# Graph attention over a dense adjacency on one Trainium2 core: the owner matrix on ScalarE, the adjacency in loads of 4096 columns

## The chip, the core and the metric

The kernel runs on one core of a Trainium2 chip. The engines are PE (TensorE), DVE (VectorE), ACT (ScalarE), POOL (GpSimd) and SP (SyncE), and 16 DMA engines move data between HBM and the core's own memory. The metric is the device time of one execution in microseconds (us); the median of the runs shown counts. Lower is better.

## What is computed

One graph attention layer over 8192 nodes with 128 features and 4 heads, on top of a layer norm and a relu, and added to the input:

```python
h = jnp.maximum(_layernorm(x, axis=-1), 0.0)
wh = jnp.matmul(h, weight).reshape(n, H, 32)
logit_parent = jnp.einsum('nhf,hf->nh', wh, a_src)
logit_child = jnp.einsum('nhf,hf->nh', wh, a_dst)
e = leaky_relu(logit_parent[:, None, :] + logit_child[None, :, :], 0.2)
att = jnp.where(adj[..., None] > 0, e, -9e15)
att = softmax(att, axis=1)
out = x + jnp.einsum('njh,jhf->nhf', att, wh).reshape(n, -1)
```

`adj` is 8192 x 8192 in f32, 268 MB, with an entry set with probability 0.000488, about four in a row. Everything else is small beside it: `x` and the output have 4.2 MB each.

## The kernel before

The kernel turns each row of `adj` into a short list of its set columns, and attends over lists. A row tile is 128 rows; there are 64.

**The table.** In a prologue DVE and ACT normalise `x`, PE projects it, and SP stores a table of 8192 rows of 132 numbers (128 features and the child logit of each head) in HBM.

**The adjacency.** SP's queue loads each tile in four chunks of 2048 columns (`load_tile`, L403 to L410), 1 MB each, into `adj_ring`, which has eight such slots: two tiles. A partition's share of a chunk is one contiguous run of 8 KB. Each slot has a semaphore of its own (`adj_landed`). SP issues a chunk's load once the chunk that the slot held two tiles earlier has been read: `signs_taken` for chunks 0 and 2, which ACT reads, `edges_by_vector` for chunks 1 and 3, which DVE reads. SP issues in order, so a load that waits holds up all behind it.

**From chunks to lists.** ACT makes a 0/1 copy in bf16 of chunks 0 and 2 in two instructions each (`take_sign` L556, then `keep_positive` L562), DVE of chunks 1 and 3 in one (`convert` L753). PE packs the eight groups of 1024 columns into words (`pack` L1269), DVE finds the largest words with MAX8 (`find_words` L795), takes them apart into single edges (L800 to L814), counts those past the fifth (`count_surplus` L818, written to `surplus`) and computes gather indices. POOL fetches five table rows per row of the tile (L508).

**The shared column.** Edges past the fifth share one more gathered column: the surplus edges of all 128 rows are laid one after another over the 128 places. PE sums the counts before each row (`sum_begin` L1278), ACT copies the sum to `begin` (`keep_begin` L602). DVE then makes the matrix `to_edge`, which says which row owns which place, in two instructions: `compare_ends` L860 writes place - surplus < begin to `ends_after`, and `make_to_edge` L865 writes (place >= begin) times that. PE sends the row's edges to their places with it (`record_edges` L1284), ACT keeps the record (`keep_record` L606), and one step later DVE picks out what it needs for the next gather (`take_surplus` L828, which waits for the record). PE uses `to_edge` again three steps later to send the shares (`send_shares` L1297).

**Attention.** DVE computes logits, ACT their exponentials (L615), DVE shares (L918 to L927) and products (L944, L948), PE sums them into the output tile, ACT copies it out (L619).

**What sets the order.** All engines run the same step for each tile, each through its own hand-written order (`every_step`, L371). In one step DVE converts tile t, finds the lists of t-2 (`LISTED`), takes the surplus of t-3, attends to t-5 and ACT copies out t-6. DVE starts a step with L872, L878, L828 and L795; ACT starts it with the sign of chunk 0. The first steps are written out, the rest is a loop. After the last step some 45 us of attention and output follow.

Of the kernel before, what the change touches and what calls it, by code (L numbers as in the profile page):

```python
# [39 lines left out]
def gat_kernel(nc: bass.Bass, x: bass.AP, adj: bass.AP, weight: bass.AP, att: bass.AP, out: bass.AP):  # L40
# [24 lines left out]
    assert WORDS == 1 << POS_BITS and D == P and POS_BITS + BITS < 24  # L65
    VECTOR_CHUNKS = (1, 3)
# [34 lines left out]
    with ExitStack() as ctx:  # L101
# [14 lines left out]
        place_one = sb("place_one", [P, P], F32)  # L116
        before = sb("before", [P, P], F32)
# [46 lines left out]
        ends_after = work[0][:, FETCHED + 3, :]  # L164
# [59 lines left out]
        adj_landed = [sem(f"adj_landed{s}") for s in range(2 * CHUNKS)]  # L224
# [45 lines left out]
        ends_compared = sem("ends_compared")  # L270
# [96 lines left out]

        def is_tile(t):
            return not isinstance(t, int) or 0 <= t < TILES

        def every_step(eng, step):  # L371

            for i in range(2):
                for r in range(LISTS):
                    step(i, r)
            with eng.Fori(2, TILES // LISTS) as i:
                for r in range(LISTS):
                    step(i, r)
            for r in range(LISTED):
                step(TILES // LISTS, r)  # L380
# [10 lines left out]
        def _(sp):  # L391
# [8 lines left out]
            def load_tile(turn, a, chunks=range(CHUNKS)):  # L400
                t, b = turn * TURN + a, a % 2
                for q in chunks:
                    s = b * CHUNKS + q  # L403

                    if is_early(t - 2) or q in VECTOR_CHUNKS:
                        wait(sp, edges_by_vector, by_vector(t - 2, q))
                    else:
                        wait(sp, signs_taken, by_scalar(t - 2, q))
                    sp.dma_start(adj_ring[:, s:s + 1, :], adj_rows[:, one(turn), a, q * CHUNK:(q + 1) * CHUNK]) \
                        .then_inc(adj_landed[s], 16)  # L410
# [16 lines left out]
            with sp.Fori(1, BITS) as turn:  # L427
                for a in range(TURN):
                    load_tile(turn, a)
            first = 0  # L430
# [105 lines left out]
        def _(act):  # L536
# [14 lines left out]
            def take_sign(t, b, before, q):  # L551

                act.wait_ge(adj_landed[b * CHUNKS + q], 16 * before + 16)
# [49 lines left out]

            def keep_record(t, k):
# [17 lines left out]
            def step(i, r):  # L622
# [5 lines left out]
                for q in SCALAR_CHUNKS:  # L628
                    if converting:
                        take_sign(now, nk % 2, 2 * n + nk // 2, q)  # L630
                        keep_positive(now, nk % 2, q)
                    if q == SCALAR_CHUNKS[0] and is_tile(attended):
                        exponentials(attended, ak % 2)
                    if q == SCALAR_CHUNKS[0] and is_tile(listed):
                        keep_begin(listed, fk % 2)
# [41 lines left out]
        def _(dve):  # L677
# [17 lines left out]
            for b in range(2):  # L695
                nc.vector.memset(taken[b], 0.0).then_inc(orders_made, 1)

# [48 lines left out]
            def convert(t, b, before, chunks):  # L746

                for q in chunks:
                    s = b * CHUNKS + q
                    dve.wait_ge(adj_landed[s], 16 * before + 16)  # L750
# [202 lines left out]
            def step(i, r):  # L953
# [55 lines left out]
                if finding:  # L1009
                    compare_ends(listed, fb)  # L1010
                if attending:
                    pick_shares(attended, ak)
                if finding:
                    make_to_edge(listed, fb, fk)
# [414 lines left out]
```

## Time and profile before

| | us |
|---|---|
| median of 3 runs | 763.75 (763.28 to 764.99) |
| profiled execution | 763.64 |
| its span on the core | 761.8 |
| DMA queue q1 (SP's): packets, MB, share of 16 engines | 41010, 281.36, 89.7% |
| DVE / ACT / PE / POOL busy, share of the span | 88 / 72 / 72 / 59% |

The profiled execution took 763.64 us and its span is 761.8, so 1.8 us lie around the span; it is within 0.1 us of the median. A window of the trace gives the busy time of each engine, the DMA share and the rate. The DMA share is the sum of packet times over the time of 16 engines; it can pass 1, since an engine's packets overlap at their ends.

### The profile page before, as it was taken

What the parts mean: (1) busy time and instruction counts of PE and PEld (TensorE: products, weight loads), DVE (VectorE), ACT (ScalarE), POOL (GpSimd) and SP (SyncE); (2) the same over time, 40 slices, a digit from 0 to 9 for tenths busy, and PEclk for the clock granted to TensorE, in tenths of its full rate; (3) what the DMA queues carried; (4) which work ended last, traced back from release to release, by engine and by line L of the source; (5) the groups of instructions that cost most, each with busy time, mean ns of one, the idle gap of its engine ahead of it and who ended that gap; (6) DMA issues with size and microseconds to landing.
All of it is one profiled execution on the core that took longest, in us unless ns stands there. A gap on an engine that the chain in (4) does not pass through costs nothing.

```text
span 761.8 us, 12725 instructions
## 1 busy us (share of the span) xinstructions
PE 550.3 (72%) x2710; PEld 364.1 (48%) x2757; DVE 670.7 (88%) x2682; ACT 550.0 (72%) x663; POOL 449.5 (59%) x397
## 2 busy tenths in 40 slices
PE   1886778768766776778677877786777767877765
PEld 1762345445445445535544544454544553554455
DVE  8957899888988898989898898899888988899884
ACT  2858887777877777777777687777877777778600
POOL 3003887666666576666666566656665776667661
PEclk9998698887988898898798798888889889879877
DMA  8999999999999999999999999999999999999821
GB/s 319 426 425 424 413 409 411 413 416 414 414 416 415 415 415 415 414 416 414 414 416 416 416 412 416 415 413 416 416 415 415 416 414 416 414 414 415 345 63 23
DMA packets 53315, 299.09 MB, mean 393 GB/s; under 512 B 11071, under 2 KB 12735, under 8 KB 20530
## 3 DMA queue, kind: packets, MB, share of 16 engines
q1 hardware_dynamic: 41010, 281.36, 89.7%
q0 software_dynamic: 12288, 17.55, 6.6%
q8 instruction: 5, 0.08, 0.0%
q14 instruction: 12, 0.10, 0.0%
HBM read 298.78 MB, written 8.52 MB: 403 GB/s over the span
## 4 chain that ended last, share of the span: by engine, by line
DMA 62%; DVE 15%; PE 13%; issue 4%; ACT 4%; POOL 1%; SPq 0%; DVEq 0%; ACTq 0%; POOLq 0%
DMA adj_ring<-in_adj_dram 61%; DVE edge L753 5%; PE words L1269 4%; PE summed L1307 3%; ACT edge L556 2%; DVE stats L711 2%; PE words L1258 1%; DVE found L795 1%; DVE work L742 1%; DMA x_all<-in_x_dram 1%; ACT edge L562 1%; PE words L1231 1%; PE small L1291 1%; PE summed L1308 1%; PE summed L1304 1%
## 5 line engine op out<-in xcount | busy, mean ns | idle before, releaser
L508 POOL DMA_INDIRECT near_all<-table,index x320 | 364.2, 1138 | 158.1 <-issue 157.8
L556 ACT ACTIVATE edge<-adj_ring 128x2048 bf16<-128x2048 f32 x124 | 236.6, 1908 | 58.7 <-DMA adj_ring<-in_adj_dram 53.6
L1269 PE MATMUL words<-edge,eye_bits 128*128 128x512 bf16 x978 | 260.7, 403 | 5.4 <-issue 3.4
L562 ACT ACTIVATE edge<-edge 128x2048 bf16<-128x2048 bf16 x124 | 236.9, 1910 | 3.9
L753 DVE TENSOR_SCALAR edge<-adj_ring 128x2048 bf16<-128x2048 f32 x132 | 167.5, 1270 | 44.7 <-DMA adj_ring<-in_adj_dram 44.7
L1269 PEld LDWEIGHTS words<-edge,eye_bits 128*128 128x128 bf16 x1024 | 101.2, 113 | 128.9 <-issue 43.2
L514 POOL DMA_INDIRECT near_all<-table,index x64 | 78.4, 1225 | 138.0 <-issue 112.1
L1291 PE MATMUL small<-child_more,work 128*128 128x44 f32 x128 | 30.0, 327 | 155.8 <-DVE work L878 155.8
L1307 PE MATMUL summed<-work,eye 128*128 128x128 f32 x640 | 123.5, 364 | 2.2 <-DVE work L948 2.2
L1307 PEld LDWEIGHTS summed<-work,eye 128*128 128x128 f32 x640 | 115.7, 274 | 2.7 <-DVE work L948 2.7
L1291 PEld LDWEIGHTS small<-child_more,work 128*128 128x128 f32 x128 | 23.4, 228 | 160.2 <-DVE child_more L872 160.0
L795 DVE MAX8 found<-words 128x8 int32<-128x256 f32 x256 | 90.6, 412 | 4.6 <-PE words L1269 4.6
L1258 PE MATMUL words<-pos_row,pos_weight 64*128 64x512 bf16 x128 | 52.3, 500 | 0.7 <-ACT parent L575 0.7
L602 ACT ACTIVATE found<-small 128x1 f32<-128x1 f32 x64 | 10.9, 171 | 57.3 <-PE small L1278 57.3
L944 DVE TENSOR_TENSOR work<-near_all,share 128x640 f32<-128x640 f32 x64 | 51.8, 810 | 0.0
L615 ACT ACTIVATE expd<-logit 128x64 f32<-128x64 f32 x64 | 16.3, 256 | 47.0 <-DVE logit L913 47.0
L1278 PEld LDWEIGHTS small<-found,before 128*128 128x128 f32 x128 | 24.4, 203 | 36.4 <-DVE used L818 27.4
L1304 PE MATMUL summed<-x_all,eye 128*128 (+1 forms) x128 | 37.7, 385 | 0.0
L1308 PE MATMUL summed<-work 128*128 128x128 f32 x128 | 35.0, 369 | 0.0
L1278 PE MATMUL small<-found,before 128*128 128x1 f32 x128 | 20.5, 229 | 18.3 <-DVE used L818 18.3
L1297 PEld LDWEIGHTS small<-share,work 128*128 128x128 f32 x128 | 23.3, 195 | 16.3 <-DVE share L927 9.8
L1308 PEld LDWEIGHTS summed<-work 128*128 128x128 f32 x128 | 30.2, 290 | 0.0
(103 smaller groups left out, 761.5 us busy)
## 6 DMA issues: line engine op xcount, KB each, us to landing
adj_ring<-in_adj_dram SPq DMA_DIRECT2D x256, 1024.0 KB, 19.4
near_all<-table,index POOLq DMA_INDIRECT x384, 5.6
table<-near_all SPq DMA_DIRECT2D x4, 1056.0 KB, 11.8
x_all<-in_x_dram SPq DMA_DIRECT2D x4, 1024.0 KB, 11.0
out_dram<-x_all SPq DMA_DIRECT2D x3, 1024.0 KB, 16.4
out_dram<-x_all SPq DMA_DIRECT2D x1, 512.0 KB, 23.0
out_dram<-x_all SPq DMA_DIRECT2D x1, 256.0 KB, 2.1
out_dram<-x_all SPq DMA_DIRECT2D x4, 64.0 KB, 1.6
```

Source lines behind the costliest of these rows:

```text
L508: pool.indirect_dma_start(near[k][:, s, :], None, table, bass.IndirectOffsetOnAxis(ap=index[k][:, s:s + 1].bitcast(U32), axis=0), bounds_c ...
L514: pool.indirect_dma_start(near[of][:, OWN, :], None, table, bass.IndirectOffsetOnAxis(ap=index[k][:, SLOTS:DECODED].bitcast(U32), axis=0), ...
L556: nc.scalar.activation(edge[b][:, q * CHUNK:(q + 1) * CHUNK], adj_ring[:, b * CHUNKS + q, :], ACT.Sign) \
L562: nc.scalar.activation(edge[b][:, q * CHUNK:(q + 1) * CHUNK], edge[b][:, q * CHUNK:(q + 1) * CHUNK], ACT.Relu).then_inc(edges_by_scalar, 1)
L753: nc.vector.tensor_scalar(edge[b][:, q * CHUNK:(q + 1) * CHUNK], adj_ring[:, s, :], 0.0, None, ALU.is_gt).then_inc(edges_by_vector, 1)
L795: done = nc.vector.max(words_found[b][:, 8 * f:8 * f + 8], words[b][:, f * QUARTER:(f + 1) * QUARTER])
L944: nc.vector.tensor_tensor(product[b][:, 0:OWN, :].rearrange("p s (h f) -> p s h f", h=H), near[k][:, 0:OWN, 0:D].rearrange("p s (h f) -> p ...
L1258: nc.tensor.matmul(words[b][:, h * BANK:(h + 1) * BANK], pos_weight[:], pos_row[:, h * BANK:(h + 1) * BANK], start=True, stop=False)
L1269: done = nc.tensor.matmul(words[b][:, h * BANK:(h + 1) * BANK], eye_bits[:, c, :], edge[b][:, at:at + BANK], start=False, stop=(c == BITS ...
L1291: nc.tensor.matmul(child_back[k % 2], to_row[k], child_more[k % 2][:].rearrange("p s h -> p (s h)"), start=True, stop=True).then_inc(child ...
L1307: nc.tensor.matmul(summed[b][:, 0:D], eye[:], product[b][:, s, :], start=False, stop=False)
L1308: nc.tensor.matmul(summed[b][:, 0:D], to_row[k], product[b][:, OWN, :], start=False, stop=True) \
```

## The change

**Loads.** A load now brings 4096 columns, 2 MB, one contiguous run of 16 KB per partition. `adj_ring` keeps its size and its layout: it is four halves instead of eight chunks, and each half has a semaphore. A half is asked for once both of its old chunks have been read: SP waits for ACT's sign of the even chunk and for DVE's conversion of the odd one. The second half of the last tile still comes as two chunks, the last with a semaphore of its own (`last_landed`).

**The owner matrix.** `compare_ends` and `make_to_edge` leave DVE. ACT computes, from the middle of the row's interval, begin + surplus/2, the distance of each place's middle to it, and the sign of surplus - 2 x distance, and clips it at zero: four instructions in place of two. `place_half` (place + 0.5) is made once in the prologue. On ACT the sign of chunk 2 now stands ahead of `keep_begin`, and the owner matrix stands ahead of `keep_positive` of chunk 2.

**The loop** ends one turn earlier and its last turn is written out, for ACT, DVE, PE and SP alike.

```diff
+            def load_half(turn, a, h):
                 t, b = turn * TURN + a, a % 2
+                s = b * HALVES + h
+                if not is_early(t - 2):
+                    wait_apart(sp, signs_taken, by_scalar(t - 2, h * HALF))
+                wait(sp, edges_by_vector, by_vector(t - 2, h * HALF + 1))
+                if is_last(t) and h == HALVES - 1:
+                    parts, landed = 1, (adj_landed[s], last_landed)
+                else:
+                    parts, landed = HALF, (adj_landed[s],)
+                for c, signal in enumerate(landed):
+                    q = h * HALF + c
+                    sp.dma_start(adj_ring[:, b * CHUNKS + q:b * CHUNKS + q + parts, :].rearrange("p c j -> p (c j)"),
+                                 adj_rows[:, one(turn), a, q * CHUNK:(q + parts) * CHUNK].squeeze(1)).then_inc(signal, 16)
...
             for k in range(PIECES):
                 if k in (1, 2):
-                    load_tile(0, 2, range(2 * k - 2, 2 * k))
+                    load_half(0, 2, k - 1)
...
+            def make_to_edge(t, b, k):
+
+                act.wait_ge(begin_kept, t + 1)
+                nc.scalar.activation(middle[:], surplus[b], ACT.Identity, bias=begin[b], scale=0.5) \
+                    .then_inc(middle_made, 1)
+                act.wait_ge(middle_made, t + 1)
+                nc.scalar.activation(gap, place_half[:], ACT.Abs, bias=middle[:], scale=-1.0).then_inc(gap_made, 1)
+                act.wait_ge(gap_made, t + 1)
+                nc.scalar.activation(gap, gap, ACT.Sign, bias=surplus[b], scale=-2.0).then_inc(gap_signed, 1)
+                wait(act, share_returned, t - LISTS + 1)
+                act.wait_ge(gap_signed, t + 1)
+                nc.scalar.activation(to_edge[k], gap, ACT.Relu).then_inc(to_edge_made, 1)
...
-            def compare_ends(t, b):
-
-                dve.wait_ge(begin_kept, t + 1)
-                nc.vector.tensor_scalar(ends_after, place[:], surplus[b], begin[b], ALU.subtract, ALU.is_lt) \
-                    .then_inc(ends_compared, 1)
-
-            def make_to_edge(t, b, k):
-                dve.wait_ge(ends_compared, t + 1)
-                nc.vector.scalar_tensor_tensor(to_edge[k], place[:], begin[b], ends_after, ALU.is_ge, ALU.mult) \
-                    .then_inc(to_edge_made, 1)
```

**ACT, one full step.** Before, from the sign of chunk 0 on (`small` to `found` is `begin`; `edge_sent_over` is PE's `record_edges`):

```order
L556 ACTIVATE edge<-adj_ring 128x2048 [waits words_packed,adj_landed4]
L562 ACTIVATE edge<-edge 128x2048 [waits signs_taken]
L615 ACTIVATE expd<-logit 128x64 [waits logit_shifted]
L602 ACTIVATE found<-small 128x1 [waits begin_summed]
L556 ACTIVATE edge<-adj_ring 128x2048 [waits adj_landed6]
L562 ACTIVATE edge<-edge 128x2048 [waits signs_taken]
L606 ACTIVATE edge_record<-small 128x14 [waits edge_sent_over]
L610 ACTIVATE list_ends<-found 128x7 [waits top_final]
L619 ACTIVATE x_all<-summed 128x128 [waits tile_summed]
```

Now (L585 and L591 are the sign and the clip of a chunk, L657 the exponentials, L631 `begin`, L648 the record; `work` holds `gap` and `to_edge`):

```order
L585 ACTIVATE edge<-adj_ring 128x2048 [waits words_packed,adj_landed2]
L591 ACTIVATE edge<-edge 128x2048 [waits signs_taken]
L657 ACTIVATE expd<-logit 128x64 [waits logit_shifted]
L585 ACTIVATE edge<-adj_ring 128x2048 [waits adj_landed3]
L631 ACTIVATE found<-small 128x1 [waits begin_summed]
L636 ACTIVATE middle<-found 128x1 [waits begin_kept]
L639 ACTIVATE work<-place_half,middle 128x128 [waits middle_made]
L641 ACTIVATE work<-work,found 128x128 [waits gap_made]
L644 ACTIVATE work<-work 128x128 [waits gap_signed,share_returned]
L591 ACTIVATE edge<-edge 128x2048 [waits signs_taken]
L648 ACTIVATE edge_record<-small 128x14 [waits edge_sent_over]
```

The sign of chunk 2 has moved ahead of `begin`, and four instructions that wait for each other stand between it and its clip.

**DVE, the middle of a step.** Before, from the shares to the second conversion:

```order
L927 TENSOR_TENSOR share<-expd,exp_inv 128x64 [waits exp_inverted]
L753 TENSOR_SCALAR edge<-adj_ring 128x2048 [waits words_packed,adj_landed5]
L860 TENSOR_SCALAR work<-place,found 128x128 [waits begin_kept]
L932 SCALAR_TENSOR_TENSOR share_more<-slot_of,edge_record,small 128x44 [waits share_returned]
L865 SCALAR_TENSOR_TENSOR work<-place,found,work 128x128 [waits ends_compared]
L938 TENSOR_REDUCE share_edge<-share_more 128x4 [waits share_picked]
L753 TENSOR_SCALAR edge<-adj_ring 128x2048 [waits adj_landed7]
```

Now:

```order
L962 TENSOR_TENSOR share<-expd,exp_inv 128x64 [waits exp_inverted]
L800 TENSOR_SCALAR edge<-adj_ring 128x2048 [waits words_packed,adj_landed2]
L967 SCALAR_TENSOR_TENSOR share_more<-slot_of,edge_record,small 128x44 [waits share_returned]
L973 TENSOR_REDUCE share_edge<-share_more 128x4 [waits share_picked]
L800 TENSOR_SCALAR edge<-adj_ring 128x2048 [waits adj_landed3]
```

The two instructions of the owner matrix are gone from between the conversions, and `adj_landed` now counts halves, so both even and odd chunks of a half wait for the same landing.

## Rows read from the trace of the kernel before

**Rows 1.** The page: span, busy time of each engine, DMA by slice and queue.

```profile
span 761.8 us, 12725 instructions
PE 550.3 (72%) x2710; PEld 364.1 (48%) x2757; DVE 670.7 (88%) x2682; ACT 550.0 (72%) x663; POOL 449.5 (59%) x397
...
DMA  8999999999999999999999999999999999999821
...
q1 hardware_dynamic: 41010, 281.36, 89.7%
q0 software_dynamic: 12288, 17.55, 6.6%
```

**Rows 2.** Windows: us, busy time of PE, PEld, DVE, ACT, POOL; clock; DMA share; GB/s.

```profile
8.00:16.00 8.00, 0.38 (x2) 0.41 (x3) 6.95 (x38) 1.48 (x4) 0.00 (x0) 1.00 1.03 421
18.00:26.00 8.00, 7.37 (x50) 6.69 (x49) 7.54 (x38) 6.71 (x22) 0.00 (x0) 1.00 1.02 431
120.00:700.00 580.00, 429.45 (x2102) 280.65 (x2140) 522.67 (x2081) 445.51 (x484) 369.78 (x322) 0.85 1.02 415
```

**Rows 3.** Source view of the loads of x, and the time from issue to landing.

```profile
L396 SPq DMA_DIRECT2D x_all<-in_x_dram x4: 426/508/1034, 1.7 to 3.2; - x4
...
DMA to landing us min/median/max: 7.8/11.0/14.0
```

**Rows 4.** Source view of the first adjacency load.

```profile
L409 SPq DMA_DIRECT2D adj_ring<-in_adj_dram x1: 620/620/620, 4.3 to 4.3; - x1
...
DMA to landing us min/median/max: 15.3/15.3/15.3
```

**Rows 5.** Source view of the eighth adjacency load.

```profile
L409 SPq DMA_DIRECT2D adj_ring<-in_adj_dram x1: 1221/1221/1221, 11.8 to 11.8; - x1
...
DMA to landing us min/median/max: 24.8/24.8/24.8
```

**Rows 6.** Source view, adjacency loads issued between 200 and 650 us.

```profile
DMA to landing us min/median/max: 17.1/19.5/20.6
```

**Rows 7.** Timeline of ACT, one step: start, length, operation, idle before it.

```profile
310.79 1.91 ACT L556 ACTIVATE edge<-adj_ring 128x2048 bf16<-128x2048 f32 x1 [0.78 <-DMA adj_ring<-in_adj_dram]
...
315.37 0.26 ACT L615 ACTIVATE expd<-logit 128x64 f32<-128x64 f32 x1 [0.73 <-DVE logit L913]
317.79 0.17 ACT L602 ACTIVATE found<-small 128x1 f32<-128x1 f32 x1 [2.16 <-PE small L1278]
```

**Rows 8.** Timeline of DVE, the same step.

```profile
311.08 0.22 DVE L828 SCALAR_TENSOR_TENSOR chosen<-slot_of,edge_record 128x11 f32<-128x11 f32 x1
```

**Rows 9.** Groups by line and shape: busy, mean ns, idle before and its releaser.

```profile
L860 DVE TENSOR_SCALAR work<-place,found 128x128 f32<-128x128 f32 x64 | 23.0, 360 | 4.8 <-ACT found L602 4.8
L865 DVE SCALAR_TENSOR_TENSOR work<-place,found,work 128x128 f32<-128x128 f32 x64 | 22.1, 346 | 0.1
L619 ACT ACTIVATE x_all<-summed 128x128 f32 x56 | 15.0, 267 | 0.0
L547 ACT ACTIVATE work<-x_all,shift,rstd 128x128 f32<-128x128 f32 x24 | 11.0, 504 | 4.7 <-DVE shift L734 4.7
```

**Rows 10.** Timeline of SP's queue at the loads of the fifth tile.

```profile
58.99 0.36 SPq L409 DMA_DIRECT2D adj_ring<-in_adj_dram  x1
...
63.58 0.34 SPq L409 DMA_DIRECT2D adj_ring<-in_adj_dram  x1
```

**Rows 11.** Source view of the last table store before them, issued at 52.6 us.

```profile
L420 SPq DMA_DIRECT2D table<-near_all x1: 395/395/395, 52.6 to 52.6; - x1
...
DMA to landing us min/median/max: 14.9/14.9/14.9
```

**Rows 12.** Timeline of DVE and ACT after the last landing.

```profile
720.25 1.43 DVE L753 TENSOR_SCALAR edge<-adj_ring 128x2048 bf16<-128x2048 f32 x1 [0.97 <-DMA adj_ring<-in_adj_dram]
...
722.90 0.22 DVE L828 SCALAR_TENSOR_TENSOR chosen<-slot_of,edge_record 128x11 f32<-128x11 f32 x1
...
731.28 0.18 ACT L606 ACTIVATE edge_record<-small 128x14 f32<-128x14 f32 x1 [2.72 <-PE small L1284]
```

More of the change, by code:

```diff
@@ L223, in gat_kernel @@
         weights_landed = sem("weights_landed")
-        adj_landed = [sem(f"adj_landed{s}") for s in range(2 * CHUNKS)]
+        adj_landed = [sem(f"adj_landed{s}") for s in range(2 * HALVES)]
+        last_landed = sem("last_landed")
         eye_zero = sem("eye_zero")
@@ L375, in every_step @@
                     step(i, r)
-            with eng.Fori(2, TILES // LISTS) as i:
+            with eng.Fori(2, TILES // LISTS - 1) as i:
                 for r in range(LISTS):
                     step(i, r)
+            for r in range(LISTS):
+                step(TILES // LISTS - 1, r)
             for r in range(LISTED):
@@ L398, in _, with load_tile @@
                     .then_inc(x_landed[k], 16)
-            def load_tile(turn, a, chunks=range(CHUNKS)):
+            def load_half(turn, a, h):
                 t, b = turn * TURN + a, a % 2
[L402 to L410, printed above, removed]
+                s = b * HALVES + h
[4 more added lines that the diff above has]
+                    parts, landed = 1, (adj_landed[s], last_landed)
+                else:
+                    parts, landed = HALF, (adj_landed[s],)
[3 more added lines that the diff above has]
+                                 adj_rows[:, one(turn), a, q * CHUNK:(q + parts) * CHUNK].squeeze(1)).then_inc(signal, 16)
+            def load_tile(turn, a):
+                for h in range(HALVES):
+                    load_half(turn, a, h)
             load_tile(0, 0)
@@ L426, in _ @@
                 load_tile(0, a)
-            with sp.Fori(1, BITS) as turn:
+            with sp.Fori(1, BITS - 1) as turn:
                 for a in range(TURN):
                     load_tile(turn, a)
+            for a in range(TURN):
+                load_tile(BITS - 1, a)
             first = 0
@@ L551, in take_sign @@
             def take_sign(t, b, before, q):
-                act.wait_ge(adj_landed[b * CHUNKS + q], 16 * before + 16)
+                wait_landed(act, t, b, before, q)
                 if q == SCALAR_CHUNKS[0]:
@@ L627, in step @@
                 converting = is_tile(now) and not (isinstance(now, int) and now < 2)
[L628 to L635, printed above, removed]
+                if converting:
+                    take_sign(now, nk % 2, 2 * n + nk // 2, SCALAR_CHUNKS[0])
+                    keep_positive(now, nk % 2, SCALAR_CHUNKS[0])
+                if is_tile(attended):
+                    exponentials(attended, ak % 2)
+                if converting:
+                    take_sign(now, nk % 2, 2 * n + nk // 2, SCALAR_CHUNKS[1])
+                if is_tile(listed):
+                    keep_begin(listed, fk % 2)
+                    make_to_edge(listed, fk % 2, fk)
+                if converting:
+                    keep_positive(now, nk % 2, SCALAR_CHUNKS[1])
                 if is_tile(listed):
```

25 lines of the change are left out of this document (17 added, 8 removed).

## The prediction

> **What bounds the kernel now.** I read the page first, then windows of the trace, then the landings of single loads, and last the timelines of one step and of the end. On the page DVE is the busiest engine with 88%, which would make it the suspect; but the DMA line is at nine tenths from the second slice to the 36th [rows 1]. The windows settle it: from 120 to 700 us the DMA share is 1.02 and the rate 415 GB/s, while DVE is busy for 522.67 of 580 us (90%) and ACT for 445.51 (77%) [rows 2]. A tile brings 4.19 MB of adjacency and 17.55 / 64 = 0.27 MB of gathers, 4.47 MB, so at 415 GB/s a step takes 10.77 us. The reader is to see that the engines wait for landings (ACT idles 0.78 us ahead of a sign [rows 7]) and that the queue is never short: a load lands 17.1 to 20.6 us after its issue, about seven loads' worth [rows 6]. So the time is three parts: a DMA stretch until the last landing, given by bytes, rate and the work per packet; and a tail of 41.6 us from the last conversion's start at 720.25 to the end at 761.8 [rows 12, 1]. DVE time saved in the stretch is worth nothing by itself.
>
> **Part 1, the larger loads: work per packet.** The adjacency's bytes stay, its packets (8 KB, a partition's run) become half as many: 8 per DMA engine and MB load before, 256 x 8 = 2048; now 127 x 8 + 2 x 8 = 1032; 1016 fewer. What is one worth? Three readings. (a) The four loads of x have 4 KB runs, 16 packets per engine and MB: landed from 1.7 + 7.8 = 9.5 to 3.2 + 14.0 = 17.2, 2.57 us each [rows 3]. The first eight adjacency loads land from 4.3 + 15.3 = 19.6 to 11.8 + 24.8 = 36.6, 17.0 / 7 = 2.43 us each [rows 4, 5]. Eight packets fewer gave 0.14 us, 17 ns each; carried on, 1016 x 17 = 17.3 us. (b) The page's two queues give two equations for time per packet and per MB: 41010 p + 281.36 s = 0.897 x 761.8 x 16 = 10934 us and 12288 p + 17.55 s = 0.066 x 761.8 x 16 = 804 us [rows 1]; p = 12.6 ns. Times 1016: 12.8 us. (c) The share of 1.02 says that some 2% of a packet of 0.3 us, 6 ns, already lies over the next one and costs no time [rows 2]; that leaves 6 ns, 6.6 us. The lower end is zero, or below: 431 GB/s is the highest rate of any full stretch of such loads [rows 2], and no row shows a run of 16 KB on this queue. I take 5 ns, near (c) but on the side of zero, because going from 4 to 8 KB raised the rate only from 421 to 431 [rows 2]: **-5.1 us**, ends 0 and -17.3.
>
> The Trainium skill (DMA: Bandwidth & Descriptors, Where 436 GB/s comes from) puts the ceiling at 435.2 GB/s. By that, 1 MB takes at least 2.409 us against the 2.43 measured, and halving such an overhead would give 2.7 us in all. The same page (Anatomy of one DMA) gives each DMA about 2 us of fixed cost, by which 127 loads fewer would save far more; here the trace disagrees, since loads in a row land 2.43 us apart and the fixed part is under the others.
>
> **Part 1, the coarser ring: when a load is asked for.** A half is asked for only when both chunks are read. In steady state DVE and ACT run some 3.5 to 7 us behind a half's landing (below), and the four halves go round in two steps, 21.5 us, so a load is asked for 14 us or more ahead of its landing, over 2.5 loads of 5.4 us. That hides the edit. Where the cover is thin is the start. The fifth tile's first chunk is asked for at 58.99, after ACT's sign, and its second at 63.58, after DVE's conversion [rows 10]. Now both go at about 63.6. What is queued ahead of them ends with the table store that lands at 52.6 + 14.9 = 67.5 [rows 11]; by bytes (x, sixteen loads and four table stores of 1.08 MB, 25.3 MB, at the 421 to 431 GB/s of [rows 2] from about 4 us on) the engines run dry near 64 or 65, and a new load needs a little over a microsecond to start. I put **+0.6 us**, ends 0 and 1.5. In the steps after it the second half follows 1.3 us behind the first and the queue fills, since a step without attention takes less than the DMA's step.
>
> **Part 2, the owner matrix.** DVE loses 360 + 346 ns [rows 9], less 0.1 of overlap, 0.6 us in each step: nothing in the stretch, for DVE then only waits longer for what lands. ACT gains four dependent instructions. Plain copies of 128 columns take 267 ns, ones with two operands per partition 504 [rows 9], `begin` 0.17 [rows 7]. The first has one column and such an operand, two have 128 and one such, the last is plain: 0.27 + 0.38 + 0.38 + 0.27, and 0.04 between each, some 1.45 us (bounds 1.1 and 2.1). ACT's busy time per step goes from 77% of 10.77 = 8.3 to 9.6 us. It does not bound, but closes a ring: `take_surplus` (311.08 [rows 8]) to the exponentials (315.37 [rows 7]) 4.3; exponentials 0.3; sign of chunk 2 1.9; `begin` 0.1; matrix 1.45; clip 1.85; record and hand-over to DVE 0.2. Together **10.1 us**, against a DMA step of about 10.7. Covered, with 0.6 us to spare; nothing in the stretch.
>
> **The tail.** Before, after the last landing DVE converts at 720.25 and starts `take_surplus` at 722.90 [rows 12], 2.7 us later. Call the last landing T. Chunk 0 of the last tile used to land at T - 8.1; now it comes with chunk 1 at T - 5.4. ACT: sign and clip to T - 1.5; DVE's logits of that step start at T - 5.3 and are ready at T - 1.0; exponentials to T - 0.8; sign of chunk 2 to T + 1.1; begin, matrix and clip to T + 4.5; record, so DVE's `take_surplus` at T + 4.6 instead of T + 2.7: +1.9. The next step's start is set by PE's record (ACT idles 2.72 us for it [rows 12]), so there the shorter DVE gives nothing; in the last listed step it gives 0.3. **+1.6 us**, ends 0 and +2.5.
>
> **The sum.** 763.64 (profiled; the median is 763.75, 0.1 off, which I leave out) - 5.1 + 0.6 + 1.6 = 760.7 us.
>
> **Rivals.**
> 1. *The per-packet work is as large as the rows of small packets say* (a, b): -12.8 to -17.3 + 2.2, 748.5 to 753. For it: two independent readings agree. Against: the share above 1, and that 421 to 431 is already flat. 0.12.
> 2. *The engines are at their ceiling*: 8 KB runs already move at what the 16 engines can, and the larger packet saves at most half a percent of the 256 x 2.43 = 622 us of adjacency, 0.6 to 3.0 us; with +2.2, 762.8 to 765.2, no change. For it: no stretch is above 431. The skill's ceiling named above would be this case. 0.24.
> 3. *Slower, by the last step*: the packets give nothing, and the pair of late hand-overs (the fifth tile's load and the last tile's even chunk) stays: 763.64 + 2.2 = 765.8, up to 767.6. It decides where the packet gain is under 0.6 us. A row of 16 KB that moves worse than one of 8 KB would be this too. 0.10.
> 4. *ACT becomes the bound*: the ring of 10.1 us would have to grow past 10.7, which needs the matrix at over 2.05 us, as if each wide instruction cost the 504 ns of [rows 9] and the waits more. At 11.0 us per step it is 0.23 x 59 = 13.6 us more, 777. Against: those 504 ns carry two operands per partition. 0.06.
> 5. *The load does not become larger packets* (a 16 KB run is cut in two by the queue): same as the third in time, less the halved number of loads; counted there and in the second.
>
> **How the numbers follow.** Forecast 760.7 us, 0.48. Over 0.2% faster means below 762.2, over 0.2% slower above 765.3; a measurement of this kernel can tell no less. Faster: the forecast and the first rival, 0.60. Same: the second, 0.24. Slower: the third and fourth, 0.16. The range of 8 in 10 goes from 753 (all of the packet cost except the linear extrapolation) to 766 (most of the third).
>
> **What would show it.** Right: q1 has some 16,000 packets fewer, the adjacency's are of 16 KB but for the last two loads; the rate from 120 to 700 us goes from 415 to about 418 GB/s at the same share; the last landing is at 716 instead of 720; `take_surplus` after it 4.6 us behind. ACT about 89% busy in the stretch, DVE 85%, and DVE's wait moves from the landing of chunk 3 to the record or the exponentials. Wrong: a DMA share that falls under 1 between 60 and 110 us or in mid stretch (ring too coarse), or a step above 10.8 us with ACT without idle time (fourth rival), or the same 2.43 us per MB in the first landings (second, third).

## The result and the profile after

| | before | changed |
|---|---|---|
| median, us | 763.51 (762.53 to 764.99, 6 runs) | 770.06 (769.42 to 770.67, 6 runs) |
| profiled execution, its span | 763.64, 761.8 | 769.96, 768.1 |

The change makes the kernel slower by 0.8%: the ratio is 1.0083, with a 95% interval of 1.0071 to 1.0094. I had forecast 760.7, faster, and a range of 753 to 766; both were wrong. In the profile the span has grown by 6.3 us.

The page of the changed kernel, beside [rows 1]:

```profile
span 768.1 us, 12587 instructions
PE 580.1 (76%) x2756; PEld 334.7 (44%) x2757; DVE 640.0 (83%) x2555; ACT 625.0 (81%) x919; POOL 458.6 (60%) x397
...
DMA  8999999999999999999999999999999999999921
...
q1 hardware_dynamic: 22722, 281.36, 89.3%
```

Its windows, beside [rows 2]; the columns are the same:

```profile
18.00:26.00 8.00, 7.52 (x52) 7.05 (x51) 7.55 (x38) 6.71 (x21) 0.00 (x0) 1.00 1.02 432
60.00:70.00 10.00, 6.31 (x22) 2.56 (x22) 7.28 (x25) 9.84 (x12) 2.03 (x2) 0.83 0.96 388
120.00:700.00 580.00, 453.62 (x2126) 252.21 (x2124) 491.92 (x1958) 502.09 (x689) 375.66 (x319) 0.87 1.01 410
```

The packets of q1 fell from 41010 to 22722, so the runs are longer, as meant. But from 120 to 700 us the rate is not 418 but 410 GB/s, below the 415 of before, at the same DMA share of 1.01. DVE fell from 522.67 to 491.92 us and ACT rose from 445.51 to 502.09. A steady load of 2 MB lands well after its issue, so the queue is not starved, and ACT still waits for landings ahead of its signs. First the loads issued between 200 and 650 us (beside [rows 6]), then ACT's step (beside [rows 7]):

```profile
L432 SPq DMA_DIRECT2D adj_ring<-in_adj_dram x82: 328/333/342, 202.1 to 640.4; - x82
...
DMA to landing us min/median/max: 14.5/14.9/19.1
```

```profile
310.23 1.91 ACT L585 ACTIVATE edge<-adj_ring 128x2048 bf16<-128x2048 f32 x1 [0.90 <-DMA adj_ring<-in_adj_dram]
312.24 0.29 ACT L636 ACTIVATE middle<-found 128x1 f32<-128x1 f32 x1
312.56 0.40 ACT L639 ACTIVATE work<-place_half,middle 128x128 f32<-128x128 f32 x1
313.00 0.40 ACT L641 ACTIVATE work<-work,found 128x128 f32<-128x128 f32 x1
313.49 0.31 ACT L644 ACTIVATE work<-work 128x128 f32<-128x128 f32 x1
313.71 1.89 ACT L591 ACTIVATE edge<-edge 128x2048 bf16<-128x2048 bf16 x1
...
320.08 0.26 ACT L657 ACTIVATE expd<-logit 128x64 f32<-128x64 f32 x1 [0.40 <-DVE logit L948]
321.13 1.91 ACT L585 ACTIVATE edge<-adj_ring 128x2048 bf16<-128x2048 f32 x1 [0.80 <-DMA adj_ring<-in_adj_dram]
```

So the kernel is bound as before, by the DMA stretch. Each step has two loads, one every 5.4 us, and the median load takes 14.9 us: nearly three are under way. The same bytes move more slowly: 410 against 415 is 1.2%, and 1.2% of 580 us is 7 us, about all of the loss. The timeline gives the owner matrix no part in it. From the start of its first instruction (312.24) to the start of the clip (313.71) pass 1.47 us, and ACT idles 0.40 us ahead of the exponentials and 0.80 us, for a landing, ahead of the next sign.

The end of the changed kernel, beside [rows 12]: SP's last loads, then DVE and ACT.

```profile
L432 SPq DMA_DIRECT2D adj_ring<-in_adj_dram x5: 328/328/426, 693.6 to 706.5; - x5
...
DMA to landing us min/median/max: 14.9/17.5/19.9
```

```profile
724.33 1.90 ACT L585 ACTIVATE edge<-adj_ring 128x2048 bf16<-128x2048 f32 x1
...
726.98 1.25 DVE L800 TENSOR_SCALAR edge<-adj_ring 128x2048 bf16<-128x2048 f32 x1
...
729.58 0.16 ACT L648 ACTIVATE edge_record<-small 128x14 f32<-128x14 f32 x1
...
729.78 0.23 DVE L875 SCALAR_TENSOR_TENSOR chosen<-slot_of,edge_record 128x11 f32<-128x11 f32 x1 [0.25 <-ACT edge_record L648]
```

The last load, issued at 706.5, lands 19.9 us later at 726.4, 6.2 us after the last one of before. `take_surplus` stands 3.4 us behind it (2.7 before), and from that landing to the end pass 768.1 - 726.4 = 41.7 us (761.8 - 720.2 = 41.6 before). The loss is made before the tail.

### The profile page after: what moved, and what is told of

The parts are those of the page before. It is cut to its first block, busy times and chain, and to the rows that moved or that the text cites. A ratio compares the mean times of both kernels' runs of the same rounds, so it can differ in the third digit from the quotient of the medians.

```text
span 768.1 us, 12587 instructions
## 1 busy us (share of the span) xinstructions
PE 580.1 (76%) x2756; PEld 334.7 (44%) x2757; DVE 640.0 (83%) x2555; ACT 625.0 (81%) x919; POOL 458.6 (60%) x397
## 3 DMA queue, kind: packets, MB, share of 16 engines
q1 hardware_dynamic: 22722, 281.36, 89.3%
## 4 chain that ended last, share of the span: by engine, by line
DMA 53%; DVE 24%; ACT 11%; issue 6%; PE 5%; POOL 1%; SPq 0%; ACTq 0%; DVEq 0%; POOLq 0%
DMA adj_ring<-in_adj_dram 51%; DVE edge L800 5%; ACT edge L585 4%; DVE found L842 4%; ACT edge L591 3%; PE words L1300 2%; DVE codes_left L857 2%; DVE stats L758 2%; DVE found L861 1%; DVE work L789 1%; DVE codes L847 1%; DMA x_all<-in_x_dram 1%; PE words L1262 1%; ACT work L639 1%; ACT work L641 1%
## 5 line engine op out<-in xcount | busy, mean ns | idle before, releaser
L537 POOL DMA_INDIRECT near_all<-table,index x320 | 339.9, 1062 | 157.2 <-issue 156.9
L1300 PE MATMUL words<-edge,eye_bits 128*128 128x512 bf16 x1024 | 312.7, 449 | 0.0
L585 ACT ACTIVATE edge<-adj_ring 128x2048 bf16<-128x2048 f32 x124 | 236.6, 1908 | 53.2 <-DMA adj_ring<-in_adj_dram 48.5
L591 ACT ACTIVATE edge<-edge 128x2048 bf16<-128x2048 bf16 x124 | 235.8, 1902 | 2.0
L543 POOL DMA_INDIRECT near_all<-table,index x64 | 111.9, 1748 | 137.0 <-issue 110.7
L1300 PEld LDWEIGHTS words<-edge,eye_bits 128*128 128x128 bf16 x1024 | 114.3, 125 | 141.1 <-issue 89.0
L1338 PE MATMUL summed<-work,eye 128*128 128x128 f32 x640 | 96.5, 306 | 2.5 <-DVE work L983 2.5
L1338 PEld LDWEIGHTS summed<-work,eye 128*128 128x128 f32 x640 | 90.1, 220 | 2.8 <-DVE work L983 2.8
L875 DVE SCALAR_TENSOR_TENSOR chosen<-slot_of,edge_record 128x11 f32<-128x11 f32 x64 | 14.8, 231 | 88.7 <-ACT edge_record L648 88.7
L1315 PE MATMUL small<-found,work 128*128 128x14 f32 x128 | 24.8, 269 | 40.2 <-ACT work L644 39.6
L1315 PEld LDWEIGHTS small<-found,work 128*128 128x128 f32 x128 | 22.1, 205 | 68.8 <-ACT work L644 65.7
L657 ACT ACTIVATE expd<-logit 128x64 f32<-128x64 f32 x64 | 16.3, 256 | 37.0 <-DVE logit L948 37.0
L1289 PE MATMUL words<-pos_row,pos_weight 64*128 64x512 bf16 x128 | 42.3, 414 | 0.7 <-ACT parent L604 0.7
L1328 PE MATMUL small<-share,work 128*128 128x44 f32 x128 | 30.9, 339 | 2.0 <-DVE share L962 1.7
## 6 DMA issues: line engine op xcount, KB each, us to landing
adj_ring<-in_adj_dram SPq DMA_DIRECT2D x2, 1024.0 KB, 19.9
```

Source lines behind the costliest of these rows:

```text
L537: pool.indirect_dma_start(near[k][:, s, :], None, table, bass.IndirectOffsetOnAxis(ap=index[k][:, s:s + 1].bitcast(U32), axis=0), bounds_c ...
L543: pool.indirect_dma_start(near[of][:, OWN, :], None, table, bass.IndirectOffsetOnAxis(ap=index[k][:, SLOTS:DECODED].bitcast(U32), axis=0), ...
L585: nc.scalar.activation(edge[b][:, q * CHUNK:(q + 1) * CHUNK], adj_ring[:, b * CHUNKS + q, :], ACT.Sign) \
L591: nc.scalar.activation(edge[b][:, q * CHUNK:(q + 1) * CHUNK], edge[b][:, q * CHUNK:(q + 1) * CHUNK], ACT.Relu).then_inc(edges_by_scalar, 1)
L1300: done = nc.tensor.matmul(words[b][:, h * BANK:(h + 1) * BANK], eye_bits[:, c, :], edge[b][:, at:at + BANK], start=False, stop=(c == BITS ...
L1315: nc.tensor.matmul(edge_sent, to_edge[k], carried[k % 2], start=True, stop=True) \
```

## The experiments

Each ratio is to the kernel before, timed beside the run on the same chip, and is given with its 95% interval.

### First round: which part of the change

**e1** cuts each load of the changed kernel into two of 2048 columns, in runs of 8 KB; the ring and its waits stay.

```diff
-                    parts, landed = HALF, (adj_landed[s],)
+                    parts, landed = 1, (adj_landed[s], adj_landed[s])
...
-                eng.wait_ge(adj_landed[b * HALVES + q // HALF], 16 * before + 16)
+                eng.wait_ge(adj_landed[b * HALVES + q // HALF], 32 * before + 32)
```

> The changed kernel, but each half is fetched by two loads of 2048 columns (8 KB per partition) issued back to back on the half's semaphore; when they are asked for and waited for stays as in the change. Theory 'run length' (a 16 KB run moves about 0.7% slower than two of 8 KB: the first halves land 4.90 us apart where two chunks took 4.87, and a steady step is 0.08 us longer): the steady step returns to 10.77 us, the last landing comes 4 to 5 us earlier, about 765.5 us. Theory 'coarse ring' (asking for a half only when both chunks are read leaves engines without work): nothing comes back, 770 us.

Measured: 780.87 us (780.24 to 781.36), ratio 1.0222 [1.0209, 1.0235]. Not back at before but 10.8 us slower still than the changed kernel. Neither theory holds. At the same place long runs are good, and something else costs 17 us.

**e2** is the kernel before with the owner matrix on ACT, `place_half` and `middle` declared where the change has them, and its loads untouched.

```diff
+        place_half = sb("place_half", [P, P], F32)
+        middle = sb("middle", [P, 1], F32)
         before = sb("before", [P, P], F32)
...
+                nc.scalar.activation(to_edge[k], gap, ACT.Relu).then_inc(to_edge_made, 1)
```

> The kernel before with the second part of the change alone: the owner matrix on ACT in four instructions, and ACT's new order; loads and ring as before. If the loads carry the loss: 763.5 us within 1 (the stretch is bound by the DMA engines, which do not see it; the tail may gain or lose up to 1). If ACT's longer step carries it: 766 to 770 us with a steady step over 10.8 us.

Measured: 779.81 (779.28 to 781.01), 1.0215 [1.0201, 1.0229]. It is worse than either theory allowed.

**e3** is the changed kernel with the owner matrix back on DVE, in the old order of ACT; the two tensors are still declared.

```diff
+                nc.vector.tensor_scalar(gap, place[:], surplus[b], begin[b], ALU.subtract, ALU.is_lt) \
+                    .then_inc(gap_made, 1)
...
+                nc.vector.scalar_tensor_tensor(to_edge[k], place[:], begin[b], gap, ALU.is_ge, ALU.mult) \
+                    .then_inc(to_edge_made, 1)
```

> The first part of the change alone: loads of 4096 columns in halves, written-out last turn; the owner matrix on DVE as before and ACT's old order. If the loads carry the loss: 769 to 771 us. If it is the pair of both parts (DVE and ACT handing each other work later): near 764 to 766 us.

Measured: 770.39 (769.50 to 770.83), 1.0086 [1.0073, 1.0099].

**e4** is the kernel before with the loop's last turn written out, as the change has it.

```diff
-            with eng.Fori(2, TILES // LISTS) as i:
+            with eng.Fori(2, TILES // LISTS - 1) as i:
                 for r in range(LISTS):
                     step(i, r)
+            for r in range(LISTS):
+                step(TILES // LISTS - 1, r)
```

> The kernel before with only the last turn of the loops written out, as the change has it for ACT, DVE, PE and SP. Theory 'code fetch': the larger straight code makes the DMA engines fetch instructions near 690 to 722 us, 16 KB each on one engine, and a bulk load waits for its slowest engine: +1 to +2 us, 764.5 to 765.5. Else 763.5 within 0.3.

Measured: 762.66 (761.04 to 763.95), 0.9988 [0.9978, 0.9998]. The longer code costs nothing.

The three slow ones can't be parts of a sum. The owner matrix alone loses 16 us, yet taking it out of the changed kernel (e3) changes nothing. And the matrix doesn't bound in e2 either: its windows show the rate down from the first tiles on, before any matrix is made.

```profile
18.00:26.00 8.00, 7.08 (x50) 6.41 (x50) 7.54 (x38) 6.61 (x22) 0.00 (x0) 1.00 1.01 419
120.00:700.00 580.00, 436.47 (x2051) 275.63 (x2089) 491.75 (x1935) 493.60 (x678) 362.02 (x314) 0.84 1.02 405
```

419 GB/s from 18 to 26 us against 431 [rows 2], at nearly the same work on every engine. (In the changed kernel this short window has 432: there, with 16 KB runs, the loss shows only in the long one.)

What e1, e2, e3 and the changed kernel share, and e4 doesn't have, is the declaration of `place_half` (512 bytes per partition) and `middle` (4, for which 32 are taken) ahead of the ring. Tensors are laid out in each partition of the core's memory in the order of their declarations, so these two move `adj_ring` from byte 58624 of each partition, 229 x 256, to byte 59168, which is 32 past 231 x 256. (The addresses are those of the built programs.) All that is declared behind it moves too.

### Second round: the ring's start address

**f1** is the changed kernel with the two declarations moved to the end of the tensors, so that the ring is back at byte 58624. **f2** is e2 with the same edit, **f5** is e1 with it, and **f4** is part 1 alone with it (e3, aligned).

```diff
-        place_half = sb("place_half", [P, P], F32)
-        middle = sb("middle", [P, 1], F32)
         before = sb("before", [P, P], F32)
...
+        place_half = sb("place_half", [P, P], F32)
+        middle = sb("middle", [P, 1], F32)
```

**f3** is the kernel before with one unused tensor of 4 bytes ahead of the ring, and nothing else; the ring starts at byte 58656.

```diff
+        pad = sb("pad", [P, 1], F32)
         before = sb("before", [P, P], F32)
```

> The changed kernel with one edit: the two new tensors (place_half, 512 bytes per partition, and middle, 4 bytes) are declared last instead of ahead of the ring, so that adj_ring starts at byte 58624 of each partition again, a multiple of 64, as in the kernel before, and not at 59168, which is 32 past one. Theory 'start address' (a DMA write whose run starts 32 bytes past a multiple of 64 takes longer: in the first clean stretch, where all kernels do the same work, e1 and e2 ran at 422 and 419 GB/s and the kernels with the old address at 427 and 431): 755 to 761 us, a rate of 418 or more from 120 to 700 us, faster than before. Theory 'run length' or 'coarse ring' (the loads themselves lose): 768 to 770 us.

> e2 (the owner matrix on ACT alone, loads of 2048 columns) with the two new tensors declared last, so that the ring keeps its old address. Start address: 763.5 within 1 us, 415 GB/s in the stretch. If ACT's work itself disturbs the loads (e2 measured 779.8): still 776 to 780.

> The kernel before with one tensor of 4 bytes per partition declared ahead of the ring and never used: every later tensor moves by 32 bytes, adj_ring to 58656. No instruction differs but in its addresses. Start address: about 779 us, 405 GB/s in the stretch, packets of 8 KB that take some 2.5% longer. All other theories: 763.5.

> e3 (loads of 4096 columns, owner matrix on DVE as before) with the two new tensors declared last, so the ring is at its old address: the first part of the change alone, as it was meant. f1 (both parts) measured 762.6, f2 (second part) 763.2. If the parts do not touch each other: 762.5 to 763.5. If the owner matrix on ACT is needed to bear the coarse ring: 764 or more.

> e1 (the changed kernel with each half fetched by two loads of 2048 columns) with the ring at its old address. With f1 it gives what the longer run is worth by itself: theory 'fixed cost per packet' (5 ns for each of 1016 packets per engine): f1 is 4 to 6 us shorter than this one. With f2 it gives the price of the coarse ring: this one 763.5 to 766.

Measured, beside the same edit with the ring 32 bytes off:

| edit | ring 32 bytes off | ring on a multiple of 256 | ratio of the latter to before | cost of the place |
|---|---|---|---|---|
| none (f3; before) | 779.65 | 763.74 | 1 | 15.9 |
| part 2 (e2; f2) | 779.81 | 763.15 | 0.9990 [0.9980, 1.0001] | 16.7 |
| 8 KB loads in the coarse ring, part 2 (e1; f5) | 780.87 | 764.89 | 1.0013 [1.0005, 1.0022] | 16.0 |
| part 1 (e3; f4) | 770.39 | 762.40 | 0.9982 [0.9973, 0.9991] | 8.0 |
| the whole change (changed; f1) | 770.06 | 762.61 | 0.9981 [0.9972, 0.9990] | 7.5 |

An unused tensor of four bytes makes the kernel before 2.1% slower (f3: 1.0210 [1.0193, 1.0226]). The whole change with its tensors declared last is 0.2% faster than before, and f4 is level with it. That gain is thin: e4, f2 and h2 (below), whose loads are as before, measure 0.9988 to 0.9990. f1 also missed what I expected of it, 755 to 761 us and 418 GB/s: the start address is the cause of the loss, but the gain behind it is smaller than I thought. The windows of f3, then of f1:

```profile
18.00:26.00 8.00, 7.52 (x50) 7.05 (x50) 7.54 (x38) 6.72 (x22) 0.00 (x0) 1.00 1.01 418
120.00:700.00 580.00, 426.80 (x2054) 277.56 (x2092) 505.40 (x2042) 435.55 (x470) 365.22 (x314) 0.84 1.02 405
```

```profile
60.00:70.00 10.00, 6.31 (x22) 2.54 (x22) 7.31 (x25) 9.84 (x12) 1.86 (x2) 0.83 0.98 388
120.00:700.00 580.00, 449.06 (x2101) 256.21 (x2140) 498.06 (x1985) 507.05 (x698) 381.94 (x322) 0.87 1.01 415
```

405 GB/s with 8 KB runs 32 bytes off, 410 with 16 KB runs (the changed kernel), 415 in place. The share of the DMA engines' time stays at 1.01 to 1.02: they are not idle, a run takes longer. The packet records of the traces say so directly: from 120 to 700 us an 8 KB packet takes 317.0 ns on average before and 324.4 in f3, a 16 KB packet 631.0 in f1 and 637.5 in the changed kernel.

### Third round: which distance, which run length, which tensor

**g1** has loads only: eight stretches of 32 of the tiles' 8 KB loads, into a ring that starts 0, 32, 64, ... 224 bytes past a multiple of 512. It leaves out the whole computation.

```diff
+    STRETCHES = [(2048, 1, 0), (2048, 1, 32), (2048, 1, 64), (2048, 1, 96), (2048, 1, 128), (2048, 1, 160), (2048, 1, 192), (2048, 1, 224)]
...
+                        sp.dma_start(ring[:, first + s * width:first + (s + 1) * width],
+                                     adj_rows[:, c, a, h * width:(h + 1) * width]).then_inc(landed[s], 16)
```

> No attention and no table: x is copied to the output, and between the two SP loads 8 x 32 MB of adjacency, 1 MB at a time with runs of 8 KB, eight in flight, nothing reading them. The eight stretches differ only in where the ring starts: 0, 32, 64, 96, 128, 160, 192 and 224 bytes past a multiple of 512. Theory 'multiple of 64': 431 GB/s and about 78 us at 0, 64, 128 and 192, and about 2 to 3% less at 32, 96, 160 and 224. If only multiples of 256 are fast, 64, 128 and 192 are slow too; if the loads alone do not show it and it needs the gathers beside them, all eight are equal.

A stretch is given as the columns of a run, the runs of a load and the distance in bytes. The windows of its stretches, in order of distance (POOL's column is empty; clock, DMA share, GB/s):

```profile
16.00:94.00 78.00, 0.00 (x0) 1.00 1.01 426
97.00:176.00 79.00, 0.00 (x0) 1.00 1.01 420
179.00:258.00 79.00, 0.00 (x0) 1.00 1.01 421
261.00:340.00 79.00, 0.00 (x0) 1.00 1.01 421
343.00:422.00 79.00, 0.00 (x0) 1.00 1.01 421
425.00:504.00 79.00, 0.00 (x0) 1.00 1.01 420
507.00:586.00 79.00, 0.00 (x0) 1.00 1.01 422
589.00:668.00 79.00, 0.00 (x0) 1.00 1.01 421
```

Only distance 0 is fast. 64, 128 and 192 cost as much as 32, so it is not a matter of 64 bytes, and the price doesn't grow with the distance: a packet takes 309.1 ns on average at 0, and 313.0 to 314.1 at the seven others. Here distance 0 is a multiple of 512; the ring of the kernel before starts at 229 x 256, which is not, and is fast as well, hence 256 and not 512. The whole kernel was not tried at a multiple of 512.

**g2** has the same loads in nine stretches: runs of 4, 8 and 16 KB, each at 0 and at 32 bytes; 8 and 16 KB at 4 bytes; and loads of 2 MB in two runs of 8 KB at 0. It leaves out the computation too.

```diff
-    STRETCHES = [(2048, 1, 0), (2048, 1, 32), (2048, 1, 64), (2048, 1, 96), (2048, 1, 128), (2048, 1, 160), (2048, 1, 192), (2048, 1, 224)]
+    STRETCHES = [(1024, 2, 0), (1024, 2, 32), (2048, 1, 0), (2048, 1, 32), (4096, 1, 0), (4096, 1, 32), (2048, 1, 4), (4096, 1, 4), (2048, 2, 0)]
```

> As g1, nine stretches of 32 MB: runs of 4 KB (two per partition and load of 1 MB) at 0 and at 32 bytes, 8 KB at 0 and 32, 16 KB (loads of 2 MB) at 0 and 32, 8 KB at 4, 16 KB at 4, and last loads of 2 MB with two runs of 8 KB at 0. Theory 'cost per run': at 0 the rate rises from 4 to 8 to 16 KB by about 2 and 1%, at 32 by more, since a badly placed start costs once per run; the last stretch equals the one of 8 KB at 0. If the cost were per byte, 8 and 16 KB would lose the same share at 32.

Its windows, in that order:

```profile
16.00:95.00 79.00, 0.00 (x0) 1.00 1.02 420
98.00:179.00 81.00, 0.00 (x0) 1.00 1.02 410
183.00:260.00 77.00, 0.00 (x0) 1.00 1.01 427
264.00:343.00 79.00, 0.00 (x0) 1.00 1.01 419
347.00:423.00 76.00, 0.00 (x0) 1.00 1.00 430
426.00:504.00 78.00, 0.00 (x0) 1.00 1.00 426
507.00:587.00 80.00, 0.00 (x0) 1.00 1.01 416
590.00:668.00 78.00, 0.00 (x0) 1.00 1.00 426
671.00:749.00 78.00, 0.00 (x0) 1.00 1.01 426
```

In place, longer runs give 420, 427, 430 GB/s; 32 bytes off, 410, 419, 426. The loss is 2.4, 1.9 and 0.9%: it falls as the run grows. By the packet records one packet takes 159.1 ns against 163.3, 309.2 against 314.0, 611.0 against 615.3: 4 to 5 ns more at each length, so the price goes by the run and not by the byte. g2 goes back and forth between 0 and 32 bytes, so g1's fast stretch isn't fast for being the first. A load of 2 MB in 8 KB runs (426) is no faster than one of 1 MB (427): what counts is the run, not the load. The Trainium skill (DMA: Bandwidth & Descriptors, How a descriptor splits into AXI transactions) says, of what a DMA reads, that a descriptor is cut into transactions at multiples of 256 bytes, and that the first of one which starts between two such starts at the boundary below, so that the bytes skipped still cost beats of 32 bytes. If what a DMA writes is cut likewise, as an estimate by that rule an 8 KB run off a multiple takes 33 transactions instead of 32 at every distance, but 1 beat more at 32 bytes and 7 more at 224. g1 and g2 agree with a price at any distance but zero, once per run; they do not agree with one that grows by beats, for 32 and 224 bytes both take 314 ns. So the rule fits in part, and why such a run costs more is not shown.

**h1** asks the same of the real kernel: the unused tensor has 64 bytes, and the ring starts at byte 58688, 64 past a multiple of 256. **h2** puts the 4-byte tensor behind the ring: the ring stays, the edges, the gathered rows and the work tiles move by 32 bytes.

```diff
+        pad = sb("pad", [P, 16], F32)
         before = sb("before", [P, P], F32)
```

```diff
         adj_ring = sb("adj_ring", [P, 2 * CHUNKS, CHUNK], F32)
+        pad = sb("pad", [P, 1], F32)
```

> The kernel before with one unused tensor of 64 bytes per partition ahead of the ring, so that the ring starts at byte 58688 of each partition: a multiple of 64, but 64 bytes past a multiple of 256. Theory A (a run is dear whenever it does not start at a multiple of 256; the loads alone moved at 420 to 422 GB/s at every distance from 32 to 224, 426 at zero): as with 4 bytes, 779.7 us, between 776 and 781, and about 405 GB/s from 120 to 700 us. Theory B (in the real kernel only starts off a multiple of 64 are dear, and 64 was slow in the loads alone for another reason): 763.7 us, between 762.5 and 765, 415 GB/s.

> The kernel before with an unused tensor of 4 bytes (it takes 32) behind the ring instead of ahead of it: the ring stays at byte 58624, and all that is declared behind it, the edges, the gathered rows and the work tiles among it, moves by 32 bytes as it does in the changed kernel. Theory A (the loads of the adjacency alone pay): 763.7 us, between 762.5 and 765, 415 GB/s. Theory B (the gathered rows or the engines' tiles pay, wholly or in part; the loads alone lost 1.4% and the whole kernel 2.1%, so 5 us may be theirs): 766 to 780 us, most likely 769.

Measured: h1 778.96 (777.88 to 779.62), 1.0197 [1.0183, 1.0211]; h2 762.90 (762.40 to 765.31), 0.9990 [0.9981, 0.9999]. The windows from 120 to 700 us, of h1 and of h2:

```profile
120.00:700.00 580.00, 432.13 (x2104) 282.25 (x2104) 508.84 (x2051) 437.06 (x472) 364.69 (x316) 0.84 1.02 406
```

```profile
120.00:700.00 580.00, 434.03 (x2144) 279.22 (x2142) 522.04 (x2093) 446.10 (x482) 370.62 (x322) 0.85 1.02 415
```

Both theories A hold. The ring alone pays, at 64 bytes off as at 32; what stands behind it could move by 32 bytes without loss.

What stays open: with loads alone, 8 KB runs 32 bytes off lose 1.4 to 1.9% by the windows of g1 and g2, 9 to 12 us over the 622 us of adjacency; the whole kernel loses 15.9. By the packet records the price of a run is larger there: 317.0 to 324.4 ns is 7.4 ns, times 2048 packets per engine 15.2 us, where loads alone pay 4 to 5 ns. The largest gather packets (4224 bytes) get longer too, from 168.0 to 175.2 ns, though their own destinations aren't the cause: h2 moves those and has 167.9. So with the ring misplaced both kinds of packet take longer beside each other. Whether that is their taking turns, or the engines' own traffic beside them, no run tells.

## Why the prediction was wrong, point by point

**What bounds the kernel** was right: the DMA stretch does. The variants differ by its rate above all. (Its line of nines in [rows 1] runs to the 37th slice, not the 36th; nothing hangs on it.)

**The term that failed** is that of part 1, "the larger loads: work per packet", -5.1 us with ends 0 and -17.3. It priced only the number of packets and took the price of each as given. The change raised that price: its two small declarations put every run 32 bytes off a multiple of 256. Measured, that costs 7.5 us with 16 KB runs (770.06 - 762.61). The gain itself was over-sized as well: in place, the 16 KB run is worth 764.89 - 762.61 = 2.3 us (f5 and f1), which is 2.2 ns for each of the 1016 packets instead of the 5 I took; the readings (a) and (b), 17.3 and 12.8 us, were far off. Reading (a) compared x's 4 KB runs with the adjacency's 8 KB, but x's tensor starts at byte 16512, 128 past a multiple of 256. Its 2.57 us per MB are 408 GB/s, what g2 gives for 4 KB runs out of place (410); in place they move at 420, 2.50 us. By these rates about half of the 0.14 us that I read as the price of packets was the price of a start address; no run moves x to show it. I wrote "zero, or below" and then took zero for the end, and gave a loss half a sentence in the third rival. It could have been found: the start addresses follow from the declarations, and the changed kernel declares two tensors ahead of the ring.

The 2 us per DMA that the prediction quotes are given by the Trainium skill (DMA: Bandwidth & Descriptors, Anatomy of one DMA) for DMAs issued from GpSimd; these loads are SP's. The sum did not use them.

**The coarser ring**, +0.6 with ends 0 and 1.5: f5 - f2 = 1.7 us. That difference holds the tail and the written-out turn too, so it is to be set beside 0.6 + 1.6 = 2.2. The cost is small but clear of the noise: 1.0013 [1.0005, 1.0022] against 0.9990 [0.9980, 1.0001]. At the fifth tile the mechanism is as I put it. SP's queue in the changed kernel, beside [rows 10]:

```profile
63.53 1.48 SPq L432 DMA_DIRECT2D adj_ring<-in_adj_dram  x2
```

```profile
DMA to landing us min/median/max: 7.9/10.2/12.5
```

Both halves go from 63.53 on, the first lands 7.9 us later, and the engines run short: 388 GB/s from 60 to 70 us against 428, a share of 0.96 instead of 1.02. That is 40 / 428 of 10 us, 0.9 us. f1 has the same 388 in place, so it is the waits and not the address. f2, in the fine ring, has 424. But the coarse ring doesn't do it alone: f4, in the same ring with the owner matrix on DVE, asks at 62.4 us already and has 415, which is 0.3 us by the same reckoning. The dip of 0.9 us needs both parts of the change. The windows of before, then of f4:

```profile
60.00:70.00 10.00, 6.22 (x22) 2.65 (x22) 8.02 (x27) 8.59 (x8) 1.15 (x1) 0.83 1.02 428
```

```profile
60.00:70.00 10.00, 5.99 (x27) 2.67 (x28) 8.65 (x34) 8.65 (x10) 2.06 (x2) 0.96 1.00 415
```

Nor was the rest wholly hidden, as I had it: f5's rate in the steady stretch is 413, where f2 and the kernel before have 415.

```profile
120.00:700.00 580.00, 447.38 (x2102) 254.87 (x2142) 497.58 (x1985) 506.29 (x693) 378.46 (x322) 0.87 1.01 413
```

**The owner matrix** held as a term of its own, but for its part in the dip at the fifth tile. I put the chain at 1.45 us, the timeline shows 1.47, with 295, 402, 402 and 310 ns for its four instructions. f2 against before is 0.9990 [0.9980, 1.0001]: no difference that can be measured. The ring of ACT, DVE and PE does not bound. DVE's wait has moved from the landing to the record, as foretold. The groups by line, beside [rows 9]; then DVE's waits, the first line of the kernel before and the others of the changed one:

```profile
L639 ACT ACTIVATE work<-place_half,middle 128x128 f32<-128x128 f32 x64 | 25.7, 402 | 2.1
L641 ACT ACTIVATE work<-work,found 128x128 f32<-128x128 f32 x64 | 25.7, 402 | 2.1
L644 ACT ACTIVATE work<-work 128x128 f32<-128x128 f32 x64 | 19.8, 310 | 5.6
L636 ACT ACTIVATE middle<-found 128x1 f32<-128x1 f32 x64 | 18.9, 295 | 2.1
```

```profile
L753 DVE TENSOR_SCALAR edge<-adj_ring 128x2048 bf16<-128x2048 f32 x132 | 167.5, 1270 | 44.7 <-DMA adj_ring<-in_adj_dram 44.7
...
L800 DVE TENSOR_SCALAR edge<-adj_ring 128x2048 bf16<-128x2048 f32 x132 | 161.1, 1224 | 0.0
L875 DVE SCALAR_TENSOR_TENSOR chosen<-slot_of,edge_record 128x11 f32<-128x11 f32 x64 | 14.8, 231 | 88.7 <-ACT edge_record L648 88.7
```

f4, with the matrix on DVE, no longer waits at the conversions either, so it is the coarser landings that take the wait from there.

**The tail**, +1.6 with ends 0 and 2.5: `take_surplus` comes 3.4 us after the last landing instead of 2.7, so +0.7 and not +1.9. From the last landing to the end it is 41.7 us against 41.6, +0.1 and not +1.6; single executions of the variants scatter by more than that (38.2 in e4, 42.3 in f5), so the term was too small to be told. Of the chain that I had reckoned, the sign of chunk 2 stands at T - 2.1 (724.33) and not at T - 0.8, and the rest follows it.

**The rivals.** The outcome, 770.06, lies between the third (765.8, up to 767.6) and the fourth (777). The third named it in half a sentence, "a row of 16 KB that moves worse than one of 8 KB", but as a matter of length. e1 refutes that: at the same place the longer run is the better one, by 10.8 us. The fourth did not occur. The second, the ceiling at 762.8 to 765.2, is close to what f1 shows once the ring is in place: 762.61. Of the signs, the moved wait came true, and the busy shares nearly (DVE 85%, ACT 87% where I had 89). q1's packets fell by 41010 - 22722 = 18288, not by 16256: each load has 16 packets of 4 bytes beside its data, and 127 loads are gone. The rate of 418 did not come, nor the last landing at 716: it came at 726.4, and at 719.1 in f1. Two signs that I had listed against me were there: the share falls under 1 between 60 and 70 us, and the first landings are 2.45 us per MB apart (21.8 to 31.6 us for two halves), no less than before.

## What to carry to other kernels

A destination of large loads should start, and each run with it, on a multiple of 256 bytes of the partition: before pricing any edit of a kernel that lives on DMA, work out where its buffers start before and after, since a small tensor declared ahead of them moves them. This was seen for HBM loads with runs of 4 to 16 KB. Declare small tensors behind the ring, or pad the ring's start. And when one part of a change, tried alone, costs more than the whole, look for what the variants share outside the code that runs.

## What the runs showed of the hardware

- A destination off a multiple of 256 bytes costs the loads 0.9 to 1.9% at 8 KB runs (g1: 426 GB/s to between 420 and 422, whatever the distance from 32 to 224 bytes; g2: 427 to 419 at 32), 2.4% at 4 KB and 0.9% at 16 KB (g2: 420 to 410, 430 to 426, at 32). That is 4 to 5 ns per run. In the whole kernel it is 15.9 us of 763.7 at 8 KB runs and 7.5 at 16 KB.
- At 4 bytes off, 8 KB runs move at 416 instead of 419 GB/s, 16 KB runs at 426 as at 32 bytes (g2).
- In place, the rate of the loads alone rises with the run: 420, 427 and 430 GB/s at 4, 8 and 16 KB. Two runs of 8 KB in one load of 2 MB give 426 (g2).
- The misplaced start doesn't show in the share of the engines' time, which stays at 1.00 to 1.02: only in the rate and in the length of the packets.
